# Both layer norms of a cross-attention and expert kernel made by GpSimd (POOL) instead of VectorE (DVE)

**Profiler page.** How to read it: one execution, slowest core, us unless ns; L and a number is a source line. 1 busy time by engine, 2 the same in 40 slices (tenths; PEclk the granted TensorE clock), 3 DMA queues, 4 the chain that set the end, 5 groups by cost and what they waited for, 6 DMA issues and landing times.

```text
span 357.1 us, 9161 instructions
## 1 busy us (share of the span) xinstructions
PE 324.1 (91%) x2556; PEld 176.7 (49%) x2580; DVE 315.1 (88%) x714; ACT 289.4 (81%) x699; POOL 161.9 (45%) x503
## 2 busy tenths in 40 slices
PE   8988799889799999999799999999999999999874
PEld 3543345444355555555445555555554545464543
DVE  3797889999979999999969999999999999987654
ACT  1579898788679999999959989898989899987421
POOL 6312325977533535353534545353535353525441
PEclk9999789999689999999989999999999999969999
DMA  7985567678547889787866777676787587966001
GB/s 251 398 323 92 101 111 140 113 133 133 121 95 150 142 144 144 138 159 127 123 139 133 160 135 157 135 153 133 159 136 154 114 165 117 164 127 127 15 17 44
DMA packets 154389, 50.21 MB, mean 141 GB/s; under 512 B 144814, under 2 KB 151982, under 8 KB 154352
## 3 DMA queue, kind: packets, MB, share of 16 engines
q1 hardware_dynamic: 152448, 45.06, 65.1%
q10 hardware_dynamic: 1904, 4.72, 3.6%
HBM read 12.20 MB, written 2.10 MB: 40 GB/s over the span
## 4 chain that ended last, share of the span: by engine, by line
DVE 36%; PE 21%; ACT 15%; issue 15%; POOL 7%; DMA 2%; SPq 1%; DVEq 1%; ACTq 0%; POOLq 0%
DVE s_max L993 19%; ACT probs L638 10%; PE scores L1435 3%; DMA probsT<-probs 2%; POOL nb L797 2%; PE scores L1523 2%; PE back L1535 2%; PE ffn L1523 2%; DVE hm L1195 2%; DVE a_max L1144 2%; POOL gu_w L865 1%; POOL nb L793 1%; PE scores L1574 1%; ACT qT L582 1%; PE heads_out L1456 1%
## 5 line engine op out<-in xcount | busy, mean ns | idle before, releaser
L638 ACT ACTIVATE probs<-scores,nb,q_scale 128x512 uint8<-128x512 f32 x256 | 197.3, 780 | 26.6 <-POOL nb L797 25.2
L993 DVE TENSOR_REDUCE s_max<-scores 128x2 f32<-128x1024 f32 x128 | 155.7, 1217 | 15.1 <-PE scores L1435 14.9
L1435 PE MATMUL scores<-kT,qT 48*128 48x512 bf16 x256 | 82.1, 400 | 8.9 <-ACT probs L638 5.2
L793 POOL TENSOR_TENSOR nb<-s_max,q_nscale 128x2 f32<-128x2 f32 x128 | 25.4, 199 | 138.1 <-DVE s_max L993 98.1
L1523 PE MATMUL ffn<-gu_w,am 128*128 128x512 bf16 x210 | 56.5, 388 | 0.9
L1435 PEld LDWEIGHTS scores<-kT,qT 48*128 48x128 bf16 x256 | 20.8, 93 | 71.2 <-ACT probs L638 44.9
L1456 PEld LDWEIGHTS heads_out<-V,probsT 128*128 128x128 f16 x1024 | 37.0, 97 | 30.1 <-issue 21.2
L638 ACT ACTIVATION_READ_ACCUMULATOR probs<-scores,nb,q_scale 128x1 f32 x256 | 51.7, 202 | 0.0
L1456 PE MATMUL heads_out<-V,probsT 128*128 128x16 f16 x1024 | 45.7, 171 | 3.0 <-DMA probsT<-probs 2.9
L797 POOL TENSOR_TENSOR nb<-nb,ln_levels 128x2 f32<-128x2 f32 x128 | 31.2, 244 | 10.0
L1523 PEld LDWEIGHTS ffn<-gu_w,am 128*128 128x128 bf16 x224 | 18.4, 99 | 21.1 <-DVE am L1195 4.6
(11 more groups left out here) (181 smaller groups left out, 519.7 us busy)
## 6 DMA issues: line engine op xcount, KB each, us to landing
w_raw<-in_w_experts ACTq DMA_DIRECT2D x5, 768.0 KB, 14.4
w_raw<-in_w_experts SPq DMA_DIRECT2D x3, 768.0 KB, 13.7
x_ln<-in_x SPq DMA_DIRECT2D x16, 128.0 KB, 2.6
x_res<-in_x SPq DMA_DIRECT2D x16, 128.0 KB, 2.6
out_x<-y SPq DMA_DIRECT2D x16, 128.0 KB, 1.8
probsT<-probs SPq DMA_TRANSPOSE x127, 3.1
ctxT<-in_ctx_t ACTq DMA_DIRECT2D x1, 512.0 KB, 3.6
wkv_sb<-in_wkv SPq DMA_DIRECT2D x2, 256.0 KB, 7.3
```

What stands on the lines that cost most here:

```text
L638: nc.scalar.activation(low[:, j, :, 0], scores[i][:, j, :], ACT.Exp, bias=nb[:, i, j:j + 1], scale=q_scale[:, parity(t), hd:hd + 1], accum ...
L793: nc.gpsimd.tensor_tensor(nb0[:, i, :], s_max[:, i, :], q_nscale[:, parity(t), 2 * pair:2 * pair + 2], ALU.mult) \
L993: nc.vector.tensor_reduce(s_max[:, pair % 2, :], scores[pair % 2][:, :, :], axis=AX.X, op=ALU.max) \
L1435: last = nc.tensor.matmul(scores[pair % 2][:, j, :], qT[r, parity(t), pair, :], kT[r, pair, :], start=True, stop=True)
```

**Old kernel.**

| | before |
|---|---|
| time, median of 3 runs | 359.88 us (359.86 to 363.6) |
| the profiled execution's own time | 358.89 us |
| its span | 357.1 us |
| PE busy | 324.1 us, 91% of the span |
| DVE busy | 315.1 us, 88% |
| ACT busy | 289.4 us, 81% |
| POOL busy | 161.9 us, 45% |
| chain that ended last, by engine | DVE 36%, PE 21%, ACT 15%, issue 15%, POOL 7% |

**Computes.**

```python
def _layernorm(x, axis=-1, eps=1e-05):
    m = jnp.mean(x, axis=axis, keepdims=True)
    v = jnp.var(x, axis=axis, keepdims=True)
    return (x - m) / jnp.sqrt(v + eps)
...
    # attention (in words): q = x @ Wq + bq, k and v from ctx @ Wkv + bkv; 16 heads of 16
    q = _fq_sym(q, axis=-1); k = _fq_sym(k, axis=-1); v = _fq_sym(v, axis=2)   # rounded to 127 levels
    attn = _fq_unsigned(softmax(q @ k^T), axis=-1)                             # rounded to 255 levels
    return (attn @ v) @ Wp + bp
...
    # 8 experts, each row goes to the one with the largest logit
    g = bitlinear(xf, wg[e]); u = bitlinear(xf, wu[e])
    y = bitlinear(jnp.square(jax.nn.relu(g)) * u, wd[e])                       # ternary weights, rounded rows
...
    x = x + _L0_xattn_ref(_layernorm(x, axis=-1), ctx_2048, ...)
    x = x + _L0_ffn_ref(_layernorm(x, axis=-1), L0_ffn_router_w, ...)
```

**Change tried.** For tiles 3 to 15 the first norm, and for tiles 0 to 14 the second, are made by POOL, each right behind its root. The first norm is thereby one slot earlier (slot 7 of the tile before, not slot 0). DVE's a_max, a_step and a_inv of the tile behind stand in slot 5 and not in slot 6. DVE keeps the first norm of tiles 0 to 2 and the second of the last tile. DVE's aggregation of the first norm's statistics waits for the norm of the tile before.

```diff
@@ POOL
+            def normed(t, ln, x, mv, r, r_done, turned, done):
+
+                after(pool, r_done, t)
+                after(pool, turned, shift(t, -1))
+                carry(pool, "pool")
+                nc.gpsimd.tensor_scalar(ln[:, :], x, mv[:, 0:1], r[:, :], ALU.subtract, ALU.mult).then_inc(done.sem, 1)
+
+            def first_norm(t):
+                normed(t, ln1, x_ln[:, parity(t), :], mv1, rstd1, rstd1_done, lnT1_psum, ln1_done)
+
+            def second_norm(t):
+                normed(t, ln2, x2[:, x2_slot(t), :], mv2, rstd2, rstd2_done, lnT2_psum, ln2_done)
@@ POOL, tile_work
                     if u == 4:
                         if exists(back1):
                             second_rstd(back1)
+                            second_norm(back1)
...
                     if u == 7:
                         if exists(back1):
                             input_square(back1)
+                        if exists(ahead3):
+                            first_norm(ahead3)
@@ DVE
             def first_aggregate(t):
                 after(dve, bn1_done, t)
+                after(dve, ln1_done, shift(t, -1))
                 carry(dve, "dve")
@@ DVE, tile_work
                         if number(t) == 0:
                             first_stats(ahead2)
                             first_aggregate(ahead2)
-                        elif exists(ahead2):
-                            first_norm(ahead2)
...
                         if exists(ffn1):
                             expert_select(ffn1)
-                        if exists(back1):
-                            second_norm(back1)
                         if is_last(t):
                             hidden_by_expert(ffn2, 0)
-                    if u == 6:
                         if exists(back1):
                             input_max(back1)
                             input_step(back1)
                             input_inverse(back1)
+                    if u == 6:
                         if exists(ffn2) and not is_last(t):
                             hidden_by_expert(ffn2, 0)
```

**Forecast.** No engine was taken to have much room, with DVE, PE and ACT nearly full. 9.2 us off DVE, 60% kept (5.5), less 2 for nb, gave 3.5 to 4 us gained: 356.0 us, between 351.5 and 360.5 (8 in 10).

**Outcome.** New time over old: 1.0743, so slower.

The change made the kernel slower: 387.4 us (median of 10 runs, 385.62 to 390.36) against 360.84 us for the kernel before on the same chips (10 runs), a ratio of 1.0743 with a 95% interval of 1.07 to 1.0787. The prediction was 356.0 us, 351.5 to 360.5.

The account below looks back on a forecast made before the run.

Parts of the forecast that it names:

- The maximum of the normed row with its two small followers only moves one slot forward.: On DVE, slot 6 to slot 5: the moved maximum, step and inverse were given no cost in the forecast.
- what stands ahead of such a maximum is on the path: On DVE: row maxima s_max feed POOL's nb, then ACT's exponentials, so work ahead of them delays the path; no size given.
- the sum: Whole kernel: 9.2 us off DVE, 5.5 us of it kept, less 2 for nb, a gain of 3.5 to 4 us.
- The size of the norm on POOL: On POOL: 28 norms of about 0.75 us each, some 21 us in all.
- The delay of nb: On POOL behind the second root: the norm pushes nb back 0.1 to 0.2 us a tile, about 2 us in 15 tiles.
- the 0.13 forecast: On POOL behind the second root: the norm would end near 178.96, where nb had started at 178.83.
- 0.33: On DVE: us given back per norm moved away, 28 x 0.33 = 9.2 us, though a norm shows 0.41.
- the 60% assumed: Whole kernel: share of DVE's 9.2 us kept, 5.5 us, as nearly full PE and ACT catch the rest.
- The other side: DVE-packed tiles: maximum waits for POOL's norm, nb late, exponentials 0.4 us later in 15 tiles, about 364 us; slower by over 1%: 0.15.

**Why the prediction was wrong.**

**The step that failed first: "The maximum of the normed row with its two small followers only moves one slot forward."** It was priced at zero, and it was most of the loss. Moved alone, with both norms left on DVE, it made the kernel 378.6 us, 18.3 over the kernel before; moved back in the changed kernel, the time fell from 387.4 to 369.0. It is the main cause. DVE's amount of work did not change by it, but the scores' maximum behind it came 0.6 us later (2.71 us after that of slot 5, not 2.10). The prediction itself had said that what stands ahead of such a maximum is on the path. What follows is late in its turn: nb, ACT's exponentials, and PE's scores of the next tile's slot 0, ahead of which PE then stood idle for 1.1 us a tile and before for 0.05.

**Behind the late exponentials PE's clock fell, which no term of the sum held.** With the maximum moved alone, ten tiles in a row had a granted clock of 0.83 (eight) or 0.91 (two); of ten tiles of the kernel before nine had 1.00 and one 0.92. The twelve matmuls of the down projection took 2.72 us, not 1.47. Idle matmuls on PE around these waits, nothing else altered, kept the clock up and brought 378.6 down to 369.4 us, with the exponentials as late as before; so at least 9 of those 18 us went by the clock. It is likely to be most of them: two slots in which nothing was moved (0 and 1) hold 1.4 of the 1.5 us by which a tile grew, and with the idle matmuls they took their old time again, while these matmuls made slot 6 longer by 0.66 us themselves.

**In the change itself the longer slot 5 weighs more than the clock.** There the moved maximum also waits for POOL's norm, and slot 5 takes 3.53 us, not 2.10. A tile at full clock takes 19.4 us (two such tiles), not 18.1; over 13 tiles that is an estimated 17 us of the 25 lost there. The other 8 or so are then the clock's, near the 7.1 us that such idle matmuls gave back there (387.4 to 380.3 us).

**The size of the norm on POOL was read off the wrong row.** The prediction took 0.75 us from POOL's rounding of the same shape; the norm took 1.22 us in nearly all of its 28 runs. The rounding has one scalar per row and writes int16, the norm has two scalars and writes f32; which of the two makes the difference was not tried. The row of 0.75 was not even clean: it ran beside hm, DVE's masked copy of the hidden rows. The same rounding takes 0.48 us in the changed kernel and in a kernel in which hm alone was moved away.

**The delay of nb was seen, and sized too small.** Forecast 0.1 to 0.2 us a tile, 2 us in all. Measured: nb of slot 5 starts 1.0 us behind its maximum in place of 0.15. The norm lasts 0.47 us longer than forecast and starts 0.24 us behind the root and not at once, which together with the 0.13 forecast makes the 0.85. The second norm on POOL cost 11.0 us (369.0 against 358.0 us with the first norm alone on POOL). Only 2.3 of them were due to its place ahead of nb, as the norm behind nb made 366.8; what the other 8.7 us are was not settled.

**A relief was measured where nothing was put ahead of a maximum.** The first norm, in POOL's idle stretch of slot 7, brought 358.0 us, 2.3 less than before. 13 x 0.33 = 4.3 us were taken off DVE, so by the medians about half was kept, not far from the 60% assumed; the interval of the ratio (0.986 to 0.9957) leaves anything from 1.5 to 5 us open. The prediction stretched its share over all 28 norms.

**The other side was named, with the wrong size.** The strongest way named was that the moved maximum would wait for POOL's norm and, with nb late, set the exponentials back by 0.4 us in each of 15 tiles beyond the relief, to about 364 us. (0.4 x 15 on 359.9 would have been 366.) That wait is there (12.2 us over 14 tiles, and 7.7 more for h_scale), but with it gone, the maximum still in slot 5 and both norms on DVE, the loss is still 18 us.

**What also looked like the cause and was not:** hm now follows the scores' maximum at once and stretches nb's operations from 0.19 to 0.43 and 0.64 us. Spare operations of DVE between the two took this away, and the time rose from 378.6 to 382.2 us. They cost DVE time themselves, so a small part of the loss may still lie there.

**Open:** with hm (0.60 us) put in the same place in place of the maximum, the kernel took 362.6 us, only 3 more than before. It lengthened slot 5 by 0.25 us, not 0.6, as DVE had been idle for 0.28 us there, and PE's idle time ahead of the scores of slot 0 was 0.5 us, not 1.1; its clock fell in some tiles and not in others. An earlier rounding on POOL is not the difference, as it starts no earlier with the maximum moved. Whether the loss grows so steeply from 0.25 to 0.6 us of delay, or something else in the moved maximum adds to it, no run tells.

**What to carry to other kernels.**

Moving an operation is not free even where the amount of work stays: ask what now stands behind it in its engine's order, and for an engine that feeds a chain of several others, count the delay at the chain's next link and not the sum of busy time. If a delay makes gaps on PE, price the matmuls behind the gap at half clock as a possibility too: here a kernel with 1.1 us of new gaps in a tile lost its full clock. Reading the granted clock per tile tells quickly whether that happens. Price an operation on another engine from a row with the same operands, and check that the row was not itself stretched by a neighbour.

**What the runs showed of the hardware.**

- A subtract and multiply of 128x256 f32 with two scalars per row takes 1.22 us on POOL and 0.41 on DVE; POOL's product with one scalar per row, written as int16, takes 0.48 undisturbed.
- The granted clock of PE fell from 1.00 to 0.50 after a few microseconds in which PE was only half busy (0.58, 0.49, 0.49), and stayed there for about 7 us. With idle matmuls put around those waits it stayed at 1.00 for eleven tiles in a row.
- POOL operations of 0.19 us on 128x2 last 0.41 to 0.71 us while DVE runs a product of two SBUF tensors (bf16, 128x1024); POOL's rounding of 128x256 lasts 0.75 beside it in place of 0.48.
